# Attention over 16 samples on timelines of 30 slots that run on into the next sample's slots, with one statistics pass for two norms and the list clearing in the MLP stage

## The chip, the cores and the metric

One Trainium2 chip, one core. The metric is the device time of one execution in microseconds (us), the median of the runs. A core has five engines: TensorE (PE in the rows; PEld is its weight load), VectorE (DVE), ScalarE (ACT), GpSimd (POOL) and SyncE (SP), which here only issues DMAs.

## The reference

An early-fusion model on 16 samples. Each sample has 324 tokens of 192 values: 196 come from an image of 12 channels of 224x224, the other 128 are given as text. Two layers follow; the change touches only the first half of the first layer. Cut to that:

```python
h = concat(einsum('bcij,ce->bije', patch_sums(x), channel_weights), txt)   # 16 x 324 x 192
x0 = layernorm(h)                     # the norm around the block
xn = _ln(x0, ln1_g, ln1_b)            # the block's own norm of the same tokens
q, k, v = split(xn @ attn_qkv_w + attn_qkv_b)         # 12 heads of 16
ao = softmax(mask(q @ k.T * scale)) @ v               # window of 64 keys back
ao = ao @ attn_proj_w + attn_proj_b
q2, k2, v2 = split(xn @ ssm_qkv_w + ssm_qkv_b)        # elu + 1 on q2 and k2
so = causal_linear_attention(q2, k2, v2) @ ssm_out_w + ssm_out_b
so = _ln(so, ssm_ln_g, ssm_ln_b)
x2 = x0 + (ao + so) @ out_w + out_b
h = h + x2 + gelu(_ln(x2, lnm_g, lnm_b) @ mlp_w1 + mlp_b1) @ mlp_w2 + mlp_b2
h = h + mixture_of_16_experts(layernorm(h))           # and a second layer, unchanged
```

## The kernel before

The program is a row of stages; the first is `attention_stage` (one sample after the other), the second `mlp_stage` (the GELU MLP of every sample, from a copy of the normed tokens in DRAM, `hT_dram`), then routing, experts, a second mixer and its experts. The change is in the first two.

In the attention stage a sample's 324 tokens are 3 chunks of 108. A head pair of a chunk is a **unit**, 18 units (`U`) per sample. A unit is: `scores` on TensorE (a bf16 mask product L566 and two products L569 from stacked bf16 parts of q and k), `row_max` on VectorE (L581), `softmax_exp` on ScalarE (L589), `transpose_p` three units later on TensorE (L598, L601), `copy_pt` on ScalarE (L611), and for every two units `times_v` (L628) into the one bank `Ob`. After 6 units ScalarE copies `Ob` out (`take_o`, L639). The linear attention has 9 units: `ssm_scores` (L713), `ssm_mask` on VectorE (L723) into 3 buffers `ST`, `ssm_out` (L735 and L742) into the same bank `Ob`, with `take_o` after each three.

The order on every engine is written out by hand. An iteration b of the loop over samples has 33 numbered **slots**. In slot n the engines issue unit n of sample b (the linear units from slot 20) and side work that the table `AT` gives to the slot: the head of sample b+1 (`pool_x`, patch sums on VectorE, L347; `spread_x`; `embed`, L376; `tokens_take`, norms, `transpose_x`, L422; `project`, L441 and L445; ELU; the splitting of q, k, q2, k2 into three bf16 parts, `first_part` L481 and `second_part` L485 on ScalarE and `split` L490 and L492 on GpSimd) and the tail of sample b-1 (`turn_o` L645, `normalise`, `transpose_o` L762, `copy_oT` L770, `proj_o` L781 and L786, `transpose_so` L825, `add_z`, `out_proj` L844, `x2_hat`, `transpose_h` L879). Every engine works strictly in its order, and semaphores join them; a slot takes as long as the slowest engine needs. All units of sample b end inside iteration b. `turn_o` is in slots 17, 19, 23, 27, 30 and 0 of the next iteration, `embed` in 8, `project` in 18 to 22 and 24, `proj_o` in 3 and 4, `out_proj` in 11. Iterations 2 to 13 are a hardware loop of two samples each, so TensorE branches back every second sample.

The parts go to DRAM and come back stacked for the score products. SyncE does this in one order per iteration: `load_x` (half an image), `store_hT`, `clear_lists` (it writes zeros over 1/16 of the two token lists that later stages use), `stack_parts` of q and k (which waits for the 18 units, then stores both parts, then loads the stacks), `load_x` of the other half, `stack_parts` of q2 and k2. `first_part` of q2 and of k2 waits until the parts of q and of k, from the same buffer, have reached DRAM.

The norms: `tokens_stats` takes mean and variance of the 324 tokens, GpSimd raises the variance to the power -1/2 (L340), `tokens_x` writes the normed tokens X, `x_stats` takes the statistics of X again, GpSimd again gives the power, and `tokens_xhat` writes the twice normed tokens and adds the output bias to X (L410). `x2_hat` adds the MLP's second bias to H (L871).

## Time and profile before

| | us |
|---|---|
| Median of 3 runs | 3684.55 |
| Lowest and highest run | 3666.75, 3693.31 |
| The profiled execution | 3681.31 |
| Its span, first to last instruction | 3679.6 |
| Attention stage in the profile | about 0 to 1534 |
| MLP stage | about 1534 to 1739 |

A page of a profiled execution gives each engine's busy time. Slices show when; the chain of work that ended last shows what set the end of the program, here in its last stage. For a loop in the middle of the program the timeline, the waits and busy times by window have to be asked. A granted clock of 0.5 is TensorE at 1.2 GHz, and 1.00 is 2.4 GHz.

### The profile page before, as it was taken

How to read it: one execution, taken by the hardware profiler on the slowest of the kernel's cores; microseconds unless marked ns; L12 is line 12 of the kernel's file. 1: busy time of each engine (PE TensorE's matmuls, PEld its weight loads, DVE VectorE, ACT ScalarE, POOL GpSimd, SP SyncE). 2: the span in 40 equal slices, each digit the busy share in tenths (PEclk: the TensorE clock that was granted, in tenths of full speed). 3: DMA queues.
4: the chain of work that ended last, by engine and by line, in shares of the span. 5: the costliest groups of instructions: out<-in, count | busy, mean ns of one | idle time of the engine just before them, and what ended most of it. 6: DMA issues, size and time to landing. Idle time of an engine off the chain costs nothing. (4 is left out here: it accounts for less than half of the span.)

```text
span 3679.6 us, 60340 instructions
## 1 busy us (share of the span) xinstructions
PE 2941.1 (80%) x16617; PEld 2153.6 (59%) x16617; DVE 1635.1 (44%) x4704; ACT 1170.1 (32%) x2964; POOL 1039.2 (28%) x1132
## 2 busy tenths in 40 slices
PE   2788888888888889799526579987999747999977
PEld 1555555555555556588513358875666545677755
DVE  3455454555455454200751124436666461344433
ACT  1334333333333334222201136661212122344421
POOL 1111111111111111000127731227665127221156
PEclk9677666666666676799556679998999857999988
DMA  4655455555555454200112223332111212111123
GB/s 103 126 103 103 94 96 97 93 101 96 97 96 97 92 100 70 48 19 15 65 46 65 64 78 113 113 102 56 39 42 33 46 52 63 45 47 48 48 56 92
DMA packets 247958, 272.05 MB, mean 74 GB/s; under 512 B 63058, under 2 KB 230205, under 8 KB 244629
## 3 DMA queue, kind: packets, MB, share of 16 engines
q1 hardware_dynamic: 220118, 221.80, 28.6%
q0 software_dynamic: 27648, 47.90, 4.6%
q8 instruction: 95, 1.56, 0.2%
q14 instruction: 97, 0.79, 0.1%
HBM read 161.66 MB, written 107.84 MB: 73 GB/s over the span
## 5 line engine op out<-in xcount | busy, mean ns | idle before, releaser
L340 POOL TENSOR_TENSOR a_rstd<-a_bna,a_half 108x3 f32<-108x3 f32 x64 | 54.3, 854 | 839.1 <-DVE a_bna L329 839.1
L581 DVE TENSOR_REDUCE a_nmax<-a_S 108x2 f32<-108x342 f32 (+1 forms) x288 | 132.8, 465 | 280.2 <-PE a_S L569 273.3
L589 ACT ACTIVATE a_P<-a_S,a_nmax 108x171 f32<-108x171 f32 (+1 forms) x576 | 191.4, 386 | 174.4 <-DVE a_nmax L581 171.9
L611 ACT COPY a_PT<-a_T 108x342 f32<-108x342 f32 (+1 forms) x288 | 117.5, 408 | 325.4 <-PE a_T L601 294.5
L2004 POOL DMA_INDIRECT h_rows<-e_ys,h_pst x192 | 196.6, 1024 | 57.5 <-issue 56.5
L1566 POOL DMA_INDIRECT e_xs<-e0s_xst,e0s_pst x192 | 189.4, 986 | 64.3 <-issue 64.3
L441 PE MATMUL a_A<-a_xnT,a_w_qk 96*96 96x324 f32 x512 | 193.4, 533 | 9.2 <-DVE a_kT L466 7.0
L566 PE MATMUL a_S<-a_window,a_identb 108*108 108x342 bf16 (+1 forms) x288 | 123.8, 430 | 62.8 <-issue 30.0
L492 POOL TENSOR_TENSOR a_parts<-a_residue,a_parts 96x648 bf16<-96x648 f32 x64 | 90.3, 1410 | 262.8 <-ACT a_parts L485 262.8
L1782 POOL COPY e1x_w2b<-e_w 128x576 f32 x88 | 71.8, 816 | 306.7 <-PE e1x_y L1822 291.9
L347 DVE TENSOR_REDUCE a_pooled<-a_xin 84x14 f32<-84x896 f32 x128 | 136.6, 1072 | 28.2 <-DMA a_xin<-x 28.2
L598 PE MATMUL a_T<-a_ident,a_P 108*108 108x108 f32 x576 | 141.8, 341 | 0.9 <-ACT a_PT L611 0.6
L2127 PE MATMUL h_proj<-h_xT,y_w_in 96*96 96x324 f32 x384 | 119.4, 455 | 26.9 <-DVE h_conv L2153 26.3
L441 PEld LDWEIGHTS a_A<-a_xnT,a_w_qk 96*96 96x96 f32 x512 | 93.5, 196 | 76.0 <-issue 28.7
L1803 DVE TENSOR_TENSOR e1x_hid<-e1x_gate,e1x_silu 128x384 f32<-128x384 f32 x88 | 49.1, 558 | 194.3 <-PE e1x_gate L1791 194.3
L1782 POOL COPY e0x_w2b<-e_w 128x192 f32 x177 | 61.5, 348 | 252.4 <-PE e0x_y L1822 250.8
L1791 PE MATMUL e1x_up<-e1x_w1b,e1x_xT 96*128 96x384 f32 x352 | 129.5, 490 | 0.0
L1574 PE MATMUL e0s_tr<-e0s_ident,e0s_xst 108*96 108x108 f32 x96 | 21.0, 391 | 135.2 <-ACT e0s_xst L1551 135.2
L1791 PE MATMUL e1x_gate<-e1x_w1b,e1x_xT 96*128 96x384 f32 x352 | 128.3, 487 | 0.0
L723 DVE TENSOR_TENSOR a_ST<-a_S,a_causal 108x432 f32<-108x432 f32 x144 | 86.3, 601 | 83.9 <-PE a_O L742 82.4
L1112 PE MATMUL m_up<-m_hT,m_w 96*128 96x324 f32 x384 | 110.7, 447 | 14.3 <-DMA m_hT<-mlp_in 14.3
L569 PE MATMUL a_S<-a_stack 96*108 96x171 bf16 (+1 forms) x576 | 117.6, 301 | 0.0
(384 smaller groups left out, 7162.3 us busy)
## 6 DMA issues: line engine op xcount, KB each, us to landing
a_stack<-a_parts_dram SPq DMA_DIRECT2D x384, 121.5 KB, 5.0
a_xin<-x SPq DMA_DIRECT2D x32, 1176.0 KB
a_parts_dram<-a_parts SPq DMA_DIRECT2D x64, 364.5 KB, 3.8
e_xs<-a_zeros SPq DMA_DIRECT2D x16, 1062.0 KB, 10.6
e0x_xb<-e_xs SPq DMA_DIRECT2D x177, 96.0 KB, 1.9
e_ys<-e0x_yo SPq DMA_DIRECT2D x177, 96.0 KB, 1.6
e_xs<-a_zeros SPq DMA_DIRECT2D x16, 528.0 KB, 11.4
e1x_xb<-e_xs SPq DMA_DIRECT2D x88, 96.0 KB, 1.9
```

Source lines behind the costliest of these rows:

```text
L347: ins = dve.tensor_reduce(pooled4[:, t, n, :], xin[:].rearrange("p (k j w) -> p j k w", k=PATCH, j=NP)[:, :, 4 * n:4 * n + 4, :], AX.XY, A ...
L441: mm = pe.matmul(out[0:HD, 0:L], w[:, k, n * HD:(n + 1) * HD], xnT[:, k, :], start=k == 0, stop=k == 1)
L566: pe.matmul(out[0:TC, 0:2 * w], identb[:], masked(c), start=True, stop=False, skip_group_check=True)
L569: mm = pe.matmul(out[0:TC, e * w:(e + 1) * w], stack[0][:, i, k, c * TC:(c + 1) * TC], stack[1][:, i, k, ks:ks + w], start=False, stop=Tru ...
L581: dve.tensor_reduce(nmax[:, u % 3, :], Sb[u % 2][0:TC, 0:2 * w].rearrange("p (e k) -> p e k", e=2), AX.X, ALU.max, negate=True).then_inc(n ...
L589: ins = act.activation(P[u % 3][:, e, KW - w:KW], Sb[u % 2][0:TC, e * w:(e + 1) * w], ACT.Exp, bias=nmax[:, u % 3, e:e + 1])
L598: mm = pe.transpose(Tb[0:TC, e * TC:(e + 1) * TC], P[u % 3][:, e, TC:KW], ident[0:TC, 0:TC])
L1566: pool.indirect_dma_start(out=mx.xs, out_offset=bass.IndirectOffsetOnAxis(ap=pst[p][:, c, k:k + 1], axis=0), in_=xst[p][:, c, :], in_offse ...
L1782: pool.tensor_copy(w2b[q % 2][:], w2[:, bass.ds(e, 1), :, :].rearrange("p o f n -> p (o f) n")).then_inc(w_down_ok, 1)
L1791: mm = pe.matmul(out[:, 0:F], xT[q % 2][0:kx, k, :], w1b[q % 2][0:kx, k, at:at + F], start=k == 0, stop=k == 1)
L2004: pool.indirect_dma_start(out=rows[:, c, k, :], out_offset=None, in_=mx.ys, in_offset=bass.IndirectOffsetOnAxis(ap=pst[:, c, k:k + 1], axi ...
L2127: mm = pe.matmul(projb[n % 2][0:HD, 0:L], w_in[:, k, part * D + h * HD:part * D + (h + 1) * HD], xT[p][:, k, :], start=k == 0, stop=k == 1)
```

## The change

A sample now has a timeline of its own, counted from its first unit, and an iteration is 30 slots. What lies beyond slot 29 of a sample falls into the first slots of the next iteration, beside the first units of the next sample: `ssm_out` and its `take_o` are at `ssm_slot(m)`, 23, 24, 25, then 27, 28, 29, then 31, 32, 33 (slots 1, 2, 3 of the next). `in_slots` walks the slots; in each it issues units first, then side work, then outputs, and each time for samples b, b-1, b+1 and b+2. `embed` is in slot 7, the projections in 12, 13, 18, 20, 22 and 26, `turn_o` in 23, 24, 25, 27 and in 1 and 5 of the next iteration, `proj_o` in 10 and 11, `out_proj` in 16, `transpose_h` in 21.

The statistics are taken once: for tokens of variance v the variance of X is v/(v + EPS), so that the factor for the second norm is (v(1 + EPS) + EPS squared) to the power -1/2, and one GpSimd instruction gives both factors. VectorE writes only the twice normed tokens. X is written by three GpSimd instructions, and the MLP's bias is added to H by GpSimd.

SyncE stores each part as soon as it is split, apart from the stacking. The clearing of the lists is issued in the MLP stage after each sample's `load_h`, from a zero tile with a whole row per partition; before, each row was 12 copies of a shorter one.

```diff
-        half = sb("half", [TC, NC])
-        zeros = sb("zeros", [128, max(r.shape[0] for r in lists) * D // 128 // B // NH])
+        half = sb("half", [TC, 2, NC])
...
         def tokens_stats(dve, b):
             h = h3(b)
+            n = 9 * b + 1
...
+            dve.wait_ge(ln1_step, n + 3)
+            need(dve, x_done, 2 * b)
...
+            dve.tensor_scalar(spread_v[:, 0, :], bna[:, :, 1], EPS, None, ALU.add).then_inc(ln1_step, 1)
+            dve.tensor_scalar(spread_v[:, 1, :], bna[:, :, 1], 1.0 + EPS, EPS * EPS, ALU.mult, ALU.add).then_inc(ln1_step, 1)
+
+        def tokens_rstd(pool, b):
+
+            pool.wait_ge(half_ok, 1)
+            pool.wait_ge(ln1_step, 9 * b + 9)
+            pool.tensor_tensor(rstd[:], spread_v[:], half[:], ALU.pow).then_inc(rstd_in, 1)
+
+        def tokens_xhat(dve, b):
+            dve.wait_ge(rstd_in, b + 1)
             need(dve, A_full, AJ * (b - 1) + 3)
+            norm_apply(dve, xhat, h3(b), bna, rstd[:, 1, :], xhat_ok)
+
+        def tokens_x(pool, b, p):
+
+            pool.wait_ge(rstd_in, b + 1)
+            pool.wait_ge(A_free[0], (AJ // 2) * b + 1)
+            need(pool, H_ok, b - 1)
+            pool.tensor_tensor(X[p][:], h3(b), bna[:, :, 0].unsqueeze(2).to_broadcast([TC, NC, D]),
+                               ALU.subtract).then_inc(x_done, 1)
+            pool.wait_ge(x_done, 2 * b + 1)
+            pool.tensor_tensor(X[p][:], X[p][:], rstd[:, 0, :].unsqueeze(2).to_broadcast([TC, NC, D]),
+                               ALU.mult).then_inc(x_done, 1)
+            pool.wait_ge(x_done, 2 * b + 2)
+            pool.tensor_tensor(X[p][:], X[p][:], rows[:, OUT_B, :].unsqueeze(1).to_broadcast([TC, NC, D]),
+                               ALU.add).then_inc(x_ok, 1)
...
+        def parts_to_dram(sp, b, t):
+            sp.wait_ge(split_ok, 4 * b + t + 1)
+            sp.dma_start(parts_dram[t].rearrange("n p l -> p n l"), parts[t % 2][:]).then_inc(parts_out[t], 16)
+
         def stack_parts(sp, b, ts):
...
             need(sp, S_full, SJ * (b - 1) + U if 0 in ts else SJ * b)
             sp.sem_inc(stack_free, 1)
-            for t in ts:
-                sp.wait_ge(split_ok, 4 * b + t + 1)
-                sp.dma_start(parts_dram[t].rearrange("n p l -> p n l"), parts[t % 2][:]).then_inc(parts_out[t], 16)
...
+        def h_bias(pool, b):
+            pool.wait_ge(H_ok, b + 1)
+            pool.tensor_tensor(h3(b), h3(b), rows[:, MLP_B2, :].unsqueeze(1).to_broadcast([TC, NC, D]),
+                               ALU.add).then_inc(sum_ok, 1)
...
         SSM0 = U + 2
-        SLOTS = SSM0 + 9 + 4
...
+        SLOTS = 30
+
+        def ssm_slot(m):
+            return SSM0 + 3 + m + m // 3
...
+        def in_slots(b, p, phases):
+
+            for n in range(SLOTS):
+                for phase in phases:
+                    for of in (0, -1, 1, 2):
+                        if has(b + of):
+                            phase(n - of * SLOTS, b + of, p if of % 2 == 0 else 1 - p)
+
+        BEFORE, AFTER = -SLOTS, SLOTS
...
+            def side(n, q, p):
+                if n == BEFORE + 7:
+                    embed(pe, q)
+                if n == BEFORE + 11:
+                    transpose_x(pe, q)
+                for at, js in ((12, [3, 4]), (13, [5, 6]), (18, [7, 8]), (20, [9, 10]), (22, [11, 12]), (26, [13])):
+                    if n == BEFORE + at:
+                        project(pe, q, js)
+                for o, at in enumerate((23, 24, 25, 27, AFTER + 1, AFTER + 5)):
+                    if n == at:
+                        turn_o(pe, q, o)
...
+            def side(n, q, p):
+                if n == BEFORE + 9:
+                    tokens_rstd(pool, q)
+                if n == BEFORE + 19:
+                    tokens_x(pool, q, p)
+                for t, at in enumerate((14, 16, 20, 22)):
+                    if n == BEFORE + at:
+                        split(pool, q, p, t)
+                if n == AFTER + 12:
+                    out_rstd(pool, q, 0)
+                if n == AFTER + 18:
+                    out_rstd(pool, q, 1)
+                if n == AFTER + 21:
+                    h_bias(pool, q)
...
             if has(b + 2):
                 load_x(sp, b + 2, 0)
-            if has(b - 1):
-                store_hT(sp, b - 1)
-            if has(b):
-                clear_lists(sp, b)
             if has(b + 1):
-                stack_parts(sp, b + 1, (0, 1))
+                parts_to_dram(sp, b + 1, 0)
+                parts_to_dram(sp, b + 1, 1)
             if has(b + 2):
                 load_x(sp, b + 2, 1)
             if has(b + 1):
+                stack_parts(sp, b + 1, (0, 1))
+            if has(b - 1):
+                store_hT(sp, b - 1)
+            if has(b + 1):
+                parts_to_dram(sp, b + 1, 2)
+                parts_to_dram(sp, b + 1, 3)
                 stack_parts(sp, b + 1, (2, 3))
...
+        zeros = sb("zeros", [128, max(r.shape[0] for r in lists) * D // 128 // B])
...
+                sp.dma_start(dst, zeros[:, 0:n]).then_inc(cleared, 16)
...
-                samples(sp, load_h)
+                def one(sp, b, p):
+                    load_h(sp, b, p)
+                    clear_lists(sp, b)
+                sp.wait_ge(zeros_ok, 1)
+                samples(sp, one)
+                sp.wait_ge(cleared, 16 * B * len(lists))
```

The same is done for the VectorE and ScalarE orders: `pool_x` in 0 to 3 and 14 to 17, `spread_x` 5, statistics 8, `tokens_xhat` 10, `k_dve` 13, ELU 18 and 20, values 22 and 26, `first_part` 13, 15, 19, 21, `second_part` 14, 16, 20, 22, and for the sample before `so_take` and its statistics 11, `so_hat` 13, `add_z` 15, `add_x2` and its statistics 17, `x2_hat` 19.

## Rows read from the trace of the kernel before

**Rows 1.** The page: busy time and instructions of each engine; TensorE's granted clock in 40 slices.

```profile
PE 2941.1 (80%) x16617; PEld 2153.6 (59%) x16617; DVE 1635.1 (44%) x4704; ACT 1170.1 (32%) x2964; POOL 1039.2 (28%) x1132
...
PEclk9677666666666676799556679998999857999988
```

**Rows 2.** Timeline of TensorE: the first and the last of 13 starts of L376.

```profile
281.72 1.57 PE L376 MATMUL a_A<-a_cw,a_spread 84*108 84x192 f32 x8 [2.25 <-DVE a_spread L361]
...
1380.33 1.55 PE L376 MATMUL a_A<-a_cw,a_spread 84*108 84x192 f32 x8 [2.25 <-DVE a_spread L361]
```

**Rows 3.** Windows: engines' busy times, then granted clock, DMA share, GB/s.

```profile
281.70:1380.30 1098.60, 928.20 (x6072) 630.50 (x6072) 570.45 (x1561) 400.92 (x1021) 176.56 (x144) 0.67 0.53 97
641.50:651.80 10.30, 7.97 (x68) 6.31 (x67) 6.76 (x23) 4.95 (x16) 0.85 (x1) 1.00 0.21 48
651.80:689.30 37.50, 35.69 (x195) 24.17 (x194) 15.76 (x56) 15.16 (x39) 3.92 (x4) 0.50 0.40 71
689.30:709.80 20.50, 16.31 (x135) 10.15 (x133) 15.72 (x31) 6.00 (x11) 5.72 (x4) 1.00 0.21 54
709.80:720.00 10.20, 8.38 (x62) 5.18 (x62) 3.38 (x7) 2.30 (x5) 4.22 (x3) 0.50 1.12 159
709.80:733.70 23.90, 18.37 (x114) 12.40 (x115) 9.31 (x20) 7.29 (x20) 4.22 (x3) 0.50 0.95 166
1542.40:1739.00 196.60, 196.59 (x928) 163.23 (x929) 13.65 (x30) 52.17 (x97) 0.00 (x0) 0.98 0.07 18
```

**Rows 4.** Timeline of TensorE: one block of projections at either clock level.

```profile
679.89 4.63 PE L441 MATMUL a_A<-a_xnT,a_w_qk 96*96 96x324 f32 x8
...
693.62 2.42 PE L441 MATMUL a_A<-a_xnT,a_w_qk 96*96 96x324 f32 x8 [0.47 <-DVE a_kT L466]
```

**Rows 5.** Waits of TensorE, 200 to 1300 us: total, times, longest.

```profile
PE a_O L735 <- ACT a_O_sb L639: 38.3, 24, 3.6
PE a_S L566 <- issue: 30.0, 5, 7.0
PE a_A L376 <- DVE a_spread L361: 27.0, 12, 2.3
PE a_B L762 <- ACT a_oT L770: 24.9, 12, 4.0
PE a_B L645 <- ACT a_O_sb L639: 17.8, 12, 1.6
PE a_A L422 <- DVE a_xhat L333: 13.7, 12, 1.1
```

**Rows 6.** Timeline of ScalarE in slots 21 to 26 of one sample.

```profile
709.26 0.73 ACT L481 CAST a_parts<-a_k2T 96x648 bf16<-96x648 f32 x1 [5.11 <-DMA a_parts_dram<-a_parts]
...
710.53 0.42 ACT L639 COPY a_O_sb<-a_O 128x324 f32<-128x324 f32 x1
```

**Rows 7.** Timeline of SyncE's DMA queue at the same time.

```profile
706.13 6.19 SPq L507 DMA_DIRECT2D a_stack<-a_parts_dram  x12
```

**Rows 8.** Groups of VectorE by shape, 281.7 to 1380.3 us.

```profile
L333 DVE TENSOR_SCALAR a_X<-H,a_bna,a_rstd 108x192 f32 x36 | 11.5, 376 | 22.2 <-POOL a_rstd L340 22.2
...
L410 DVE TENSOR_TENSOR a_X<-a_X,a_rows 108x576 f32<-108x576 f32 x12 | 9.1, 759 | 0.4
```

**Rows 9.** Groups of GpSimd by shape, the same stretch.

```profile
L492 POOL TENSOR_TENSOR a_parts<-a_residue,a_parts 96x648 bf16<-96x648 f32 x48 | 67.7, 1411 | 204.2 <-ACT a_parts L485 204.2
```

**Rows 10.** Line L532 on VectorE: min/median/max ns, first and last start.

```profile
L532 DVE SCALAR_TENSOR_TENSOR a_q2T<-a_elu_e,a_q2T x32: 491/492/494, 75.6 to 1422.7; 96x324 f32<-96x324 f32 x32
L532 DVE SCALAR_TENSOR_TENSOR a_k2T<-a_elu_e,a_k2T x32: 725/960/1126, 78.3 to 1425.6; 96x324 f32<-96x324 f32 x32
```

**Rows 11.** DMA issues of the page: KB each, median us to landing.

```profile
e_xs<-a_zeros SPq DMA_DIRECT2D x16, 1062.0 KB, 10.6
...
e_xs<-a_zeros SPq DMA_DIRECT2D x16, 528.0 KB, 11.4
```

**Rows 12.** Timeline of TensorE at the start of the MLP stage.

```profile
1542.41 16.81 PE L1112 MATMUL m_up<-m_hT,m_w 96*128 96x324 f32 x48 [14.31 <-DMA m_hT<-mlp_in]
```

More of the change, by code:

```diff
@@ L404, in tokens_xhat @@
[L404 to L415 removed]
+            dve.wait_ge(ln1_step, n)
@@ new lines, in attention_stage, with units, outputs @@
+        BEFORE, AFTER = -SLOTS, SLOTS
+        def pe_iteration(pe, b, p):
+            def units(n, q, p):
+                if 0 <= n < U:
+                    scores(pe, q, p, n)
+                if n == U:
+                    transpose_k2(pe, q, p)
+                if SSM0 <= n < SSM0 + 9:
+                    ssm_scores(pe, q, p, n - SSM0)
+                if 0 <= n - 3 < U:
+                    transpose_p(pe, q, n - 3)
+            def side(n, q, p):
[9 more added lines that the diff above has]
+                        turn_o(pe, q, o)
+                if n == AFTER + 7:
+                    transpose_o(pe, q, [6, 7])
+                if n == AFTER + 8:
+                    transpose_o(pe, q, [8, 9])
+                if n == AFTER + 10:
+                    proj_o(pe, q, [10, 11])
+                if n == AFTER + 11:
+                    proj_o(pe, q, [12, 13])
+                if n == AFTER + 14:
+                    transpose_so(pe, q)
+                if n == AFTER + 16:
+                    out_proj(pe, q)
+                if n == AFTER + 21:
+                    transpose_h(pe, q)
+            def outputs(n, q, p):
+                if 0 <= n - 5 < U and n % 2:
+                    times_v(pe, q, p, (n - 5) // 2)
+                for m in range(9):
+                    if n == ssm_slot(m):
+                        ssm_out(pe, q, p, m)
+                if n == U + 1:
+                    states(pe, q, p)
+            in_slots(b, p, (units, side, outputs))
```

250 lines of the change are left out of this document (114 added, 136 removed).

## The prediction

> **What bounds the kernel now.** The page [rows 1] gives TensorE 80% of the span, far ahead of VectorE's 44%, and a granted clock of 6 to 7 tenths in the slices of the attention stage, 8 to 9 in the MLP stage behind it. So I looked first at one sample's length, then at the clock, then at the waits. The starts of L376 [rows 2] are 12 samples apart: (1380.33 - 281.72) / 12 = 91.6 us each. Windows [rows 3]: of those 1098.6 us TensorE is busy for 928.2, so 14.2 us per sample are idle. The next six windows cut one sample where the granted clock changes: 10.3 us at 2.4 GHz, 37.5 at 1.2, 20.5 at 2.4, 23.9 at 1.2. Busy at the high level are 7.97 + 16.31 = 24.3 us, at the low level 35.69 + 18.37 = 54.1. A block of eight projection matmuls takes 4.63 us at the low level and 2.42 at the high one [rows 4]. So TensorE bounds the stage, at a clock that is low two thirds of the time. VectorE is busy 570.45 / 12 = 47.5 us per sample, ScalarE 33.4, GpSimd 14.7 [rows 3]: each matters only where TensorE waits for it.
>
> The waits [rows 5] cover 1100 us, 12 samples: ssm_out for the copy of the O bank (38.3 us), the loop's jump back (30.0, in 5 places), embed for the spread patch sums (27.0), transpose_o for the copies of its banks (24.9), turn_o for the O copy (17.8), transpose_x for the twice normed tokens (13.7). The clock windows end next to two of them: the first high window at 651.8 behind embed's 2.25 us, the second at 709.8 inside the wait for the O bank. Why that wait is long: ScalarE had nothing to do before 709.26, because the part of k2 goes into the buffer of the part of k, whose way to DRAM was not over (5.11 us), and the O copy stood behind it and began at 710.53 [rows 6]. SyncE had issued the parts late, since it issues them only where it also stacks them, and spends 6.19 us on one lot of 12 loads [rows 7].
>
> **The change part by part.** The profiled execution took 3681.3 us, 3.2 under the median of 3684.55; the sum is made against 3681.3. I count 15 sample lengths in the stage (16 samples, of which the last has no successor's head beside it).
>
> Waits that go. ssm_out's wait for the O bank: between the groups of three linear units there is now an empty slot, with the last projection or the next sample's units in it, and ScalarE no longer stands behind the DRAM store, since the parts are issued when they are split. turn_o's: its first three moved behind the third O copy. embed's: spread_x is in slot 5, embed in 7, with the patch sums all done in slot 3. transpose_x's: the norm has 10, the transposes 11, and one GpSimd round trip is gone. transpose_o's: still in two neighbouring slots (7 and 8), but with a whole attention unit and embed between them, where before the slots were nearly empty. Together 38.3 + 27.0 + 24.9 + 17.8 + 13.7 = 121.7, over 12 is 10.1 us per sample [rows 5]. The jump back (2.5) stays.
>
> Waits that come. ST has three buffers, and ssm_mask of the seventh linear unit (slot 26) needs ssm_out of the fourth, now in slot 27. VectorE stands in that wait with the last values and a normalise behind it, and TensorE needs that mask's bank for the ninth ssm_scores in slot 28. scale_xn (slot 11) has only one unit before the projection in slot 12. No such wait is in the trace. Below, nothing; above, the 10.1 that went. The nearest row is turn_o's wait, 17.8 / 12 = 1.5 us [rows 5]; I take two of that size, 3.0. Net: -7.1 us per sample, ends -10.1 and 0.
>
> Clock. TensorE's work is the same, so the level at which it runs is the other term. Turning one busy low us into high saves 1 - 2.42 / 4.63 = 0.48 us in projections [rows 4]; I take 0.45, since the small matmuls of the units gain less. Without the wait in which it ends now, I expect the high stretch to hold through the last linear units: 8.38 busy us from 709.8 to 720.0, and some 2 more of that work behind them, are now low [rows 3]. 10 x 0.45 = 4.5 us per sample. For the rest two things I let cancel: embed no longer ends a high stretch, but the block that began it (proj_o, slot 3) now comes in slot 10. Ends: all high busy time lost, +24.3 x 0.8 = +19 us; 33 more low us made high, -15 us. I take -4.5.
>
> VectorE. It loses per sample three normalisations of 0.376, the add L410 of 0.759 and the add L871 of 0.752 [rows 8], three statistics of X (of the size of a normalisation, about 0.35 each), their aggregates and one small op: about 4.3 us of 47.5. On TensorE's path I cost this at nothing: TensorE has as much in hand in the slots, and what VectorE was late for (xhat, spread) is counted above. If that cover fails, at the high clock, it is worth up to 4.3.
>
> GpSimd. tokens_x is three instructions over 576 values per partition and h_bias one. L492 does 648 values in 1.41 us [rows 9], so 1.25 each, 5.0 us per sample, on an engine that has 76 us free. But tokens_x (slot 19, 3.8 us) stands ahead of the third split in GpSimd's order, ScalarE waits for that split's residue in second_part (slot 20), and behind that on ScalarE are first_part of k2 and the O copy of slot 22, which the first ssm_out needs in slot 23. Between the units and that O copy TensorE has two projection blocks and a share of the linear units, by [rows 4] 2 x 4.63 us at the low level and 2 x 2.42 at the high one; so at nothing, upper end 3.8 us per sample.
>
> A row speaks for more: the ELU op L532 takes 0.49 us for q2 and 0.73 to 1.13 for k2, always while GpSimd splits [rows 10]. The new GpSimd work lies in slots 19 to 22, beside both. If two such ops are stretched by 0.45 us, that is 0.9 us on VectorE per sample, with none of it on TensorE's path in my sum. The Trainium skill (SBUF — State Buffer, Who interferes with whom) says that VectorE and GpSimd share a port pair by an exclusive lock, where a VectorE op with two SBUF inputs against a GpSimd op that reads SBUF fully blocks until the other ends. By that rule the moved work is not free: up to 1.25 us for each of the four instructions, 5 us of VectorE's time, which would eat all the 4.3 it was relieved of. The trace agrees as far as the stretched k2 rows go, though these two ops have their second input in SBUF and most neighbours read PSUM; a blocked op beside the ELU would end in the GpSimd rival below.
>
> SyncE. Clearing leaves the attention stage: two issues per iteration and 1590 KB, landing in 10.6 and 11.4 us [rows 11]. Nobody waited for it there, so 0. The part stores move ahead of load_x of the second half, store_hT behind the first stacking: every store then waits for its own split only. Stacks of q and k are issued after slot 17 and needed 12 slots later; nothing on TensorE waited for a stack in the loop [rows 5], so 0. In the MLP stage a sample takes 196.6 / 16 = 12.3 us [rows 3] with DMA 7% busy; the clears (10.6 to 11.4 us, whole rows now) fit beneath it. Once, they don't: load_h of sample 1 is queued behind the clears of sample 0. TensorE starts at 1542.41 [rows 12] and wants sample 1 some 6 us later. I take +4 us once, ends 0 and +12; the zero fill ahead of load_h is in that.
>
> **Sum**: 15 x (-7.1 - 4.5) + 4 = -170. 3681.3 - 170 = 3511, and in terms of the median 3684.55 - 170 = 3515.
>
> **The rivals.** *High clock nearly throughout.* With the gaps gone and projections spread over slots 10 to 26, the clock rises once and stays until the jump back. For it: both high windows ended at a wait that goes. Against it: in the high stretch VectorE was busy for 15.7 of 20.5 us [rows 3], so TensorE would soon meet VectorE in slots 0 to 8, where patch sums run. 33 low us made high, 14.9, with 7.1, less 2 for VectorE: -20 us, times 15 plus 4: 3388.
>
> *GpSimd in the way.* The 3.8 us of tokens_x pass through ScalarE's second_part to the O copy and TensorE: 15 x (-11.6 + 3.8) + 4 = -113: 3572. For it: the chain above and the stretched k2 ops. Against it: the row's slots have slack at the low clock.
>
> *Nothing to be had.* The new waits in slots 26 to 29 and around the ELU equal the old, the clock share stays: 3665 to 3690.
>
> *Slower: the clock falls.* Before, blocks of 4.63 us stood nearly back to back (slots 18 to 21, hardly a unit between them), and the clock rose at 689.3 in the second. Now attention units part them. If a single block is not enough to raise the clock, high busy time is lost at 1 / 0.55 - 1 = 0.82 us for each. It decides once more than 7.1 / 0.82 = 8.7 of the 24.3 high us are lost. Half lost: +10.0 - 7.1 = +2.9 per sample, 3684.55 + 44 + 4 = 3732. Against it: the clock also rose at 641.5, behind proj_o's one block.
>
> **How the numbers follow.** Chances: forecast 0.50, high clock 0.17, GpSimd 0.18, nothing 0.08, clock falls 0.07. The likeliest gives 3515. The forecast's own spread, from new waits of 0 to 6 and a clock term of -10 to +1 us per sample, is 3400 to 3600. Leaving out half of the high-clock case below and the top two cases above gives 3390 to 3635. A measurement of this kernel tells about 1% from no change. Faster by over 1%: 0.50 + 0.17 + 0.18 = 0.85; within 1%: 0.08; slower: 0.07.
>
> **What the changed profile would show.** Starts of L376 about 80 us apart. Among TensorE's waits L735 for the O copy and L376 for spread under 1 us per sample, L566 for issue unchanged; a new wait of ssm_scores L713 for the mask of about 1 us. Granted clock over the loop 0.72 to 0.78 against 0.67, with high windows past slot 26. VectorE near 43 us per sample, GpSimd near 19. ScalarE's L481 no longer waits for the DRAM store. In the MLP stage one wait of a few us for load_h early on, and the same 12.3 us per sample after it. The prediction fails if the clock share moves by more than a tenth, if TensorE's waits add up to more than 10 us per sample, or if L735 or L645 still wait for ScalarE, now held by GpSimd's residue.

## The result and the profile after

The changed kernel takes 3315.53 us in the median (3303.04 to 3320.48) against 3688.93 beside it: ratio 0.902 (0.898 to 0.906; the two medians alone give 0.899), 373 us less by the medians. I had forecast 3515, range 3390 to 3635. The direction was right; the forecast gain of 170 us is less than half of the measured one. The profiled execution took 3303.04 us. Of a_gap1 and of b_fold below, one execution each was slower as a whole, at a lower clock (3485.15 and 3663.84 us), and is left out of their medians and ratios.

The page after, engines' busy time and TensorE's granted clock in 40 slices, for [rows 1]:

```profile
PE 2693.3 (82%) x16617; PEld 2014.3 (61%) x16617; DVE 1624.2 (49%) x4496; ACT 1164.4 (35%) x2964; POOL 1127.3 (34%) x1180
...
PEclk9678898998898799755667999799998578999978
```

The same 16,617 matmuls keep TensorE busy 248 us less, and most of the attention stage's slices of the clock read 8 or 9 where [rows 1] has 6. The work is the same, so I put the lower busy time down to the clock; the windows below let one check it.

Timeline of TensorE, two starts of embed (L367 now) ten samples apart, for [rows 2]:

```profile
244.95 1.49 PE L367 MATMUL a_A<-a_cw,a_spread 84*108 84x192 f32 x4
...
894.81 1.37 PE L367 MATMUL a_A<-a_cw,a_spread 84*108 84x192 f32 x6
```

That is 65.0 us per sample against 91.6, and no idle time before either. Windows over the ten samples, then over two samples cut where the clock changes, and the MLP stage, for [rows 3]:

```profile
244.95:894.81 649.86, 599.91 (x5063) 425.36 (x5061) 474.10 (x1170) 330.94 (x851) 200.60 (x150) 0.88 0.60 112
512.98:564.18 51.20, 47.42 (x435) 33.34 (x433) 39.49 (x99) 26.61 (x64) 20.05 (x15) 1.00 0.47 96
564.18:574.42 10.24, 10.17 (x75) 7.54 (x74) 7.74 (x19) 6.09 (x22) 0.00 (x0) 0.50 1.17 149
574.42:625.62 51.20, 46.02 (x420) 32.27 (x418) 38.34 (x96) 26.29 (x63) 20.07 (x15) 1.00 0.54 111
625.62:639.28 13.66, 12.59 (x87) 9.53 (x88) 9.30 (x21) 6.63 (x23) 0.00 (x0) 0.50 1.04 164
...
1163.90:1360.50 196.60, 196.53 (x936) 163.80 (x937) 13.73 (x30) 52.18 (x97) 0.00 (x0) 0.99 0.39 149
```

Read the first row against the first of [rows 3], per sample: TensorE busy 60.0 us where it was 928.20 / 12 = 77.4; idle (649.86 - 599.91) / 10 = 5.0 where it was 14.2. So of 26.6 us per sample, 17.4 are less busy time and 9.2 fewer waits. In the two samples cut, 10.2 and 12.6 busy us are at the low level, where 54 were; over the ten samples the clock of 0.88 means 15.6 us at the low level each, (1 - 0.88) x 2 x 65.0. Some 39 busy us less at the low level, at the 0.45 us saved for each that I had taken from [rows 4], are 17.6 us: the clock accounts for the whole 17.4. One high stretch fills most of a sample, where there were two short ones. VectorE is busy 47.4 us per sample, as before, ScalarE 33.1, GpSimd 20.1.

Waits of TensorE, 130 to 1150 us (15.7 samples): total, times, longest, for [rows 5]:

```profile
PE a_S L719 <- DVE a_ST L729: 22.5, 29, 0.8
PE a_S L572 <- issue: 18.4, 5, 3.8
PE a_S L572 <- DVE a_ST L729: 14.0, 20, 0.8
PE a_S L719 <- DVE a_state L705: 8.4, 14, 0.6
PE a_B L888 <- DVE a_X L324: 5.9, 2, 5.4
PE a_B L831 <- DVE a_so L324: 4.0, 1, 4.0
PE a_T L604 <- ACT a_PT L617: 2.5, 7, 0.8
```

All five waits that the prediction removed are gone, and none of the new ones in the loop but the jump back is over 0.9 us (L888 and L831 wait after the last sample's head). The new ones are for masks and for the kept states: (22.5 + 14.0 + 8.4) / 15.7 = 2.9 us per sample. The timeline of TensorE where the clock falls, at 564.18, has three of them in a row just before it; at the next fall, at 625.62, it has one and then the jump back, inside whose wait the clock falls:

```profile
560.25 0.40 PE L719 MATMUL a_S<-a_stack 96*108 96x108 bf16 x4 [0.73 <-DVE a_ST L729]
...
561.71 0.30 PE L572 MATMUL a_S<-a_window,a_identb 108*108 108x216 bf16 x1 [0.54 <-DVE a_ST L729]
...
562.95 0.30 PE L572 MATMUL a_S<-a_window,a_identb 108*108 108x216 bf16 x1 [0.85 <-DVE a_ST L729]
...
622.00 0.40 PE L719 MATMUL a_S<-a_stack 96*108 96x108 bf16 x4 [0.80 <-DVE a_ST L729]
...
626.62 0.42 PE L572 MATMUL a_S<-a_window,a_identb 108*108 108x216 bf16 x1 [3.70 <-issue]
```

VectorE by shape over the ten samples (count, busy us, mean ns), for [rows 8] and [rows 10], with two groups of the kernel before, over twelve samples, behind them; then VectorE's and GpSimd's timelines at one such instruction:

```profile
L538 DVE SCALAR_TENSOR_TENSOR a_k2T<-a_elu_e,a_k2T 96x324 f32<-96x324 f32 x20 | 35.9, 1793 | 0.7
L324 DVE TENSOR_SCALAR a_X<-a_X,a_bna,a_rstd 108x192 f32<-108x192 f32 x30 | 22.1, 789 | 0.0
L538 DVE SCALAR_TENSOR_TENSOR a_q2T<-a_elu_e,a_q2T 96x324 f32<-96x324 f32 x20 | 15.4, 772 | 0.7
```

```profile
L532 DVE SCALAR_TENSOR_TENSOR a_k2T<-a_elu_e,a_k2T 96x324 f32<-96x324 f32 x24 | 22.2, 927 | 0.8
L333 DVE TENSOR_SCALAR a_X<-a_X,a_bna,a_rstd 108x192 f32<-108x192 f32 x36 | 11.4, 374 | 0.0
```

```profile
548.91 3.10 DVE L538 SCALAR_TENSOR_TENSOR a_k2T<-a_elu_e,a_k2T 96x324 f32<-96x324 f32 x1
```

```profile
548.89 1.41 POOL L497 TENSOR_TENSOR a_parts<-a_residue,a_parts 96x648 bf16<-96x648 f32 x1 [2.39 <-ACT a_parts L490]
550.26 1.40 POOL L880 TENSOR_TENSOR H<-H,a_rows 108x576 f32 x1
```

The ELU step of k2, which took 0.73 to 1.13 us [rows 10] (0.49 for q2, of the same shape), lasts 3.10 here, and ends at 552.01, 0.35 us after the second of two GpSimd instructions has ended. The old means were 927 ns for k2T and 492 for q2T, and 374 for the norm of X2, which has GpSimd's new instructions beside it now (at 544.70 us, for one). So these three groups grew by 1.7 + 0.6 + 1.2 = 3.5 us per sample, and took back what VectorE was relieved of.

TensorE in the MLP stage starts 378 us earlier than in [rows 12]:

```profile
1163.97 15.48 PE L1196 MATMUL m_up<-m_hT,m_w 96*128 96x324 f32 x48 [14.20 <-DMA m_hT<-mlp_in]
```

Its 196.60 us window holds 196.53 busy: no stall for load_h. The two profiled executions differ by 378 us too, so the whole gain is the attention stage's.

### The profile page after: what moved, and what is told of

It reads as the page before. It is cut to its first block and busy times, and to the rows that moved or that the text cites. A ratio compares the mean times of both kernels' runs of the same rounds, so it can differ in the third digit from the quotient of the medians.

```text
span 3301.3 us, 60169 instructions
## 1 busy us (share of the span) xinstructions
PE 2693.3 (82%) x16617; PEld 2014.3 (61%) x16617; DVE 1624.2 (49%) x4496; ACT 1164.4 (35%) x2964; POOL 1127.3 (34%) x1180
## 5 line engine op out<-in xcount | busy, mean ns | idle before, releaser
L446 PE MATMUL a_A<-a_xnT,a_w_qk 96*96 96x324 f32 x512 | 166.2, 472 | 5.5 <-DVE a_q2T L535 3.4
L401 POOL TENSOR_TENSOR a_rstd<-a_spread_v,a_half 108x6 f32<-108x6 f32 x16 | 21.4, 1334 | 424.0 <-DVE a_spread_v L395 424.0
L572 PE MATMUL a_S<-a_window,a_identb 108*108 108x342 bf16 (+1 forms) x288 | 111.7, 388 | 43.7 <-issue 18.4
L338 DVE TENSOR_REDUCE a_pooled<-a_xin 84x14 f32<-84x896 f32 x128 | 136.5, 1072 | 11.4 <-DMA a_xin<-x 10.9
L2220 PE MATMUL h_proj<-h_xT,y_w_in 96*96 96x324 f32 x384 | 119.5, 456 | 27.1 <-DVE h_conv L2246 26.6
L604 PE MATMUL a_T<-a_ident,a_P 108*108 108x108 f32 x576 | 125.7, 307 | 4.2 <-ACT a_PT L617 2.6
L2533 POOL DMA_INDIRECT e_xs<-e1s_xst,e1s_pst x96 | 94.7, 986 | 79.1 <-ACT e1s_xst L2553 47.0
L1196 PE MATMUL m_up<-m_hT,m_w 96*128 96x324 f32 x384 | 109.4, 443 | 14.2 <-DMA m_hT<-mlp_in 14.2
L1868 DVE COPY e0x_w1b<-e_w 97x256 f32 x177 | 52.1, 294 | 136.3 <-issue 93.1
L446 PEld LDWEIGHTS a_A<-a_xnT,a_w_qk 96*96 96x96 f32 x512 | 83.4, 173 | 58.1 <-issue 8.9
```

The costliest lines, as they stand in the source:

```text
L338: ins = dve.tensor_reduce(pooled4[:, t, n, :], xin[:].rearrange("p (k j w) -> p j k w", k=PATCH, j=NP)[:, :, 4 * n:4 * n + 4, :], AX.XY, A ...
L446: mm = pe.matmul(out[0:HD, 0:L], w[:, k, n * HD:(n + 1) * HD], xnT[:, k, :], start=k == 0, stop=k == 1)
L572: pe.matmul(out[0:TC, 0:2 * w], identb[:], masked(c), start=True, stop=False, skip_group_check=True)
L604: mm = pe.transpose(Tb[0:TC, e * TC:(e + 1) * TC], P[u % 3][:, e, TC:KW], ident[0:TC, 0:TC])
L2220: mm = pe.matmul(projb[n % 2][0:HD, 0:L], w_in[:, k, part * D + h * HD:part * D + (h + 1) * HD], xT[p][:, k, :], start=k == 0, stop=k == 1)
```

## The experiments

Ratios are to the kernel before on the same chip, with 95% intervals. "A sample", "busy" and "clock" are of one profiled execution each: the mean over ten samples in the middle of the loop (twelve for the kernel before); busy is TensorE's. The kernel before took 3670.24 to 3688.93 us beside the different runs, so a difference between two variants' medians carries ten or twenty us from that alone; where it matters I go by the intervals.

```
run          median us  ratio (interval)          a sample  busy  clock
before       3688.93    1                           91.6    77.4  0.67
after        3315.53    0.902 (0.898 to 0.906)      65.0    60.0  0.88
b_fill       3674.53    1.000 (0.998 to 1.003)      90.4    76.0  0.82
b_fill2      3583.69    0.974 (0.967 to 0.982)      85.4    70.0  0.83
b_fold       3620.39    0.986 (0.979 to 0.993)         -     -     -
b_clear      3667.43    0.998 (0.995 to 1.001)      91.1    76.6  0.67
b_sp         3792.68    1.033 (1.029 to 1.036)      98.7    75.8  0.67
a_34         3335.84    0.907 (0.900 to 0.914)      67.2    59.2  0.88
a_twopass    3355.99    0.912 (0.908 to 0.916)      69.6    64.4  0.81
a_spread7    3361.26    0.914 (0.908 to 0.920)      67.9    62.9  0.83
a_gapL       3308.86    0.903 (0.898 to 0.908)      64.5    59.5  0.89
a_gapM       3318.41    0.904 (0.898 to 0.910)      65.0    59.2  0.89
a_gap0       3398.84    0.926 (0.922 to 0.931)      72.5    66.6  0.79
a_gap1       3435.19    0.936 (0.929 to 0.943)      72.6    66.4  0.79
a_gap5       3497.73    0.952 (0.948 to 0.957)      78.0    69.9  0.74
a_st4        3319.23    0.906 (0.900 to 0.910)      68.7    63.9  0.83
a_noempty    3285.28    0.893 (0.887 to 0.900)      65.3    59.6  0.88
c_best       3287.31    0.894 (0.891 to 0.898)      66.0    60.2  0.87
c_flat       3321.31    0.903 (0.900 to 0.906)      67.8    64.2  0.82
a_flat       3311.80    0.900 (0.894 to 0.907)      66.5    63.3  0.82
```

**Is it the clock, and do pauses set it?** My theory for the missing 13 us per sample: a pause of TensorE costs its own length and also the high stretch that it ends. First, pauses put into the changed kernel.

```diff
+                if n == BEFORE + 15:                       # TensorE
+                    pe.matmul(a_bank(pe, q, 7)[0:HD, 0:128], ...).then_inc(gap_a, 1)
+                    pe.wait_ge(gap_b, q + 1)
+                if n == BEFORE + 15:                       # GpSimd
+                    pool.wait_ge(gap_a, q + 1)
+                    pool.tensor_tensor(gap_t[:], rows[:, 0, :], rows[:, 1, :], ALU.add).then_inc(gap_b, 1)
```

a_gap1. 

> The changed kernel with a short forced pause of TensorE in slot 15 of every sample, in the middle of its high clock stretch: it waits there for one small GpSimd addition, some 0.6 to 1.2 us. Theory, that the clock and not the waits as such made most of the gain: a pause this short leaves the clock up, costs about itself, 16 x 0.6 to 1.2 = +10 to +20 us, and the granted clock over the loop stays at 0.88. Rival, that every us of waiting costs one us and the clock follows something else: the same here; the long pause tells them apart.

a_gap5 is the same with five additions. 

> The same pause with five GpSimd additions, some 2.5 to 3 us. Theory: the clock falls in slot 15 and rises again only in a dense block of slots 18 to 20, so the pause costs itself and 5 to 12 us of low clock at about half speed: per sample 2.7 + 3 to 6, together +90 to +140 us, and the granted clock falls from 0.88 to about 0.80. Rival: 2.7 x 16 = +43 us and the same clock.

Waits of TensorE, 130 to 1150 us, in a_gap1, then the same row of a_gap5:

```profile
PE a_O L636 <- POOL a_gap_t L1080: 27.0, 14, 2.0
```

```profile
PE a_O L636 <- POOL a_gap_t L1080: 64.9, 14, 4.8
```

Both pauses came out longer than planned, 1.93 and 4.6 us. I had expected the first to leave the clock up and to cost its own length; it missed by far. It added 120 us, 15 x 8.0, and in the ten samples 6.4 us each are more busy time for the same work, at a clock of 0.79. The other 2.7 us of pause added 63 us, 15 x 4.2 (5.4 per sample by the ten samples). So the first pause is the dear one, 8.0 us for 1.9; what follows still costs one and a half to two times its length. Two more place it elsewhere: a_gap0 waits for the addition at the end of slot 15, a_gapL and a_gapM have the pause in slot 4.

a_gap0. 

> The changed kernel with the same GpSimd addition as in the run with one addition, started in slot 15, but TensorE waits for it only at the end of that slot, after its times_v: the pause should be 1.0 to 1.4 us and not 1.93. Theory (each pause in the high stretch that is long enough to end it costs a whole low stretch, nearly whatever its length): 15 x 6 to 8, 3405 to 3435, high stretches cut near slot 15. Rival (a pause of about 1 us is bridged, as the waits of 0.5 to 0.8 us for masks are): its own length, 15 x 1 to 1.5, 3330 to 3345, clock 0.85 or more.

a_gapL. 

> The changed kernel with the same pause (TensorE waits for one GpSimd addition, 1.5 to 2 us) in slot 4, where the clock is low in most samples, and not in slot 15. Theory (a pause costs several times its length only where it ends a high stretch; in the low stretch it costs itself and at most delays the rise): 15 x 2 to 4 = 3345 to 3375. Rival (any pause of that length costs the same wherever it lies): 3425 to 3450, as in slot 15.

a_gapM. 

> The changed kernel with the pause of the run with one addition (a matmul that is not read, a GpSimd addition behind it, TensorE waits), placed in slot 4 and not in 15. In the run meant for this, TensorE's sequencer released the addition before its queued matmuls were done, and there was no pause (3309, no cost). Theory (a pause costs several times its length only where it ends a high stretch; in slot 4 the clock is low already): 15 x 2 to 4 = 3345 to 3375. Rival (any such pause costs a low stretch more, or delays the rise by as much): 3400 to 3450, as in slot 15.

Waits in the same stretch, a_gap0 and a_gapM:

```profile
PE a_S L574 <- POOL a_gap_t L1081: 24.1, 15, 1.7
```

```profile
PE a_S L574 <- POOL a_gap_t L1080: 10.6, 14, 0.8
```

a_gap0 paused 1.6 us and costs 83 us, 15 x 5.6; in the ten samples its clock and its sample length, 0.79 and 72.5 us, are those of a_gap1. Its own length alone would have been 24 us. a_gapL had no pause: it incremented the semaphore from TensorE's queue (without the matmul), and GpSimd was done before TensorE came to the wait; it tells only that the addition itself is free. a_gapM paused 0.76 us, since GpSimd stands idle in slot 4, and costs nothing that can be measured (+3 us, where its own length would be 11), less than the 30 to 60 expected. The clock is low there already: from 552 to 554 us, around such a pause, a window has 0.50. It differs from a_gap1 in place and in length, so these runs don't say which of the two spares it.

Then the other way round: the kernel before, with TensorE kept busy in the waits of embed and of the second O copy by matmuls that nobody reads.

```diff
+            fill(pe, a_bank(pe, b, 0), 10)     # in embed, ahead of its wait; 20 in b_fill
+                if c == 1:
+                    fill(pe, b_bank(pe, b, 3), 14)     # in ssm_out, ahead of its wait; 28 in b_fill
```

b_fill. 

> The kernel before, with matmuls of no use put into two of TensorE's waits: 20 small f32 ones before embed waits for the spread sums, 28 before ssm_out waits for the O bank; nothing else moves, and none of the waits goes. Theory: the clock stays up where it fell at 651.8 and 709.8, so the program gets faster although TensorE does more: -8 to -14 us per sample, 3470 to 3570, granted clock in the loop from 0.67 to about 0.80. Rival, that the gain of the change came from the waits alone: no change, or a few us slower.

b_fill2. 

> The kernel before with half as many idle matmuls in the same two waits, 10 and 14. In the first such run the 20 and 28 took 4.53 and 6.32 us per sample, 5 us more than the waits they stood in; these take 2.3 and 3.2, just the waits. Theory (the clock makes most of the gain): the rest of the sample runs as in that run, 90.4 us per sample less 5.4, so about 85 against 91.7: 15 x -6.7 = -100 us, 3570. Rival (waits alone): the waits are only filled and nothing is gained, 3670.

Windows of b_fill2 over ten samples, then the two low stretches of one sample:

```profile
279.24:1133.15 853.91, 700.00 (x5540) 496.54 (x5540) 472.14 (x1301) 333.05 (x850) 147.22 (x120) 0.83 0.55 104
598.60:612.20 13.60, 7.01 (x33) 5.73 (x34) 5.08 (x10) 4.04 (x13) 0.00 (x0) 0.50 0.78 156
636.10:656.60 20.50, 18.60 (x76) 11.86 (x76) 7.05 (x23) 9.08 (x22) 2.25 (x2) 0.50 0.52 92
```

Work without a use made the kernel 2.6% faster. The 24 fillers take 5.6 us of each 70.0, so the real work takes 64.4 where it took 77.4: 13 us per sample from the clock alone, with no part of the change in it. TensorE's idle time didn't shrink: 15.4 us per sample against 14.2, since other waits took the place of the filled ones. The low stretches of 37.5 and 23.9 us [rows 3] are 20.5 and 13.6 here. b_fill raised the clock as much (real work 64.3), but its fillers last 11.7 us, and that ate nearly all. The theory predicted b_fill2's time to 14 us; b_fill's I had missed by 100, since I had taken the fillers for shorter.

**Which part of the change did it?** One part at a time in the kernel before.

b_fold: one statistics pass, X and the H bias on GpSimd (the functions of the diff in the old slots). 

> The kernel before with one part of the change alone: one statistics pass for both norms, the normed tokens X and the bias of H by GpSimd; slots, SyncE's order and the clearing as before (X is written between the second and the third split). Theory: VectorE loses 4 us per sample, but TensorE's waits for it (spread sums, twice normed tokens) are set by slots, so only the 1.1 us wait for the normed tokens goes: -0 to -2 us per sample, 3640 to 3675. Rival, that the work taken from VectorE made a good part of the gain: -60 us or more. GpSimd rival: later splits, slower by up to 50 us.

b_clear: only the list clearing moved. 

> The kernel before with one part of the change: the lists are cleared in the MLP stage. Theory: nobody on TensorE's path waited for these stores: 3670 to 3700, the MLP stage's 12.3 us per sample unchanged. Rival (SyncE's 2 x 12 issues, 12.4 us per iteration, and the traffic delay the stores and stacks that ScalarE and TensorE wait for): the O bank's wait shrinks and the stage gains over 1%, below 3650.

b_sp: only SyncE's order, parts stored apart from stacking. 

> The kernel before with one part of the change: SyncE stores each part right after it is split, apart from the stacking. My prediction gave ssm_out's wait for the O bank (38.3 us in 12 samples) to this order: then that wait and ScalarE's wait for the part's buffer go, -3.2 us per sample and more with the clock that falls inside that wait, 3688 - 48 to -110 = 3580 to 3640. Rival (ScalarE waits because of the slots in which parts are split and copied; the store of k's part was issued 0.1 us after its split before, too): wait and time unchanged, 3670 to 3700.

b_fold brought 1.4%, some 52 us: more than the 0 to 30 of my theory and less than the 60 of the rival. b_clear brought nothing, as expected. b_sp was to gain 48 to 110 us and made the kernel 3.3% slower. Its waits of TensorE, 200 to 1300 us, and SyncE's queue in one sample:

```profile
PE a_S L567 <- DMA a_stack<-a_parts_dram: 135.0, 11, 13.1
PE a_O L736 <- ACT a_O_sb L640: 31.8, 22, 2.9
```

```profile
656.59 6.62 SPq L496 DMA_DIRECT2D a_parts_dram<-a_parts  x2
672.07 0.35 SPq L301 DMA_DIRECT2D a_xin<-x  x1
672.71 5.66 SPq L508 DMA_DIRECT2D a_stack<-a_parts_dram  x12
```

The O copy's wait is 2.9 us per sample where it was 3.2, so SyncE's order alone was not what held ScalarE: my reading of [rows 6, 7] fails. And the stacks of q now stand behind load_x, which waits for VectorE's patch sums until 672.07; the next sample's first scores wait 12.3 us for them. With the old slots the new order is a loss; with the new slots, where the patch sums are done earlier, TensorE has no such wait, in the changed kernel or in a_34.

Then the parts taken out of the changed kernel.

a_34: SLOTS = 34 in place of 30, so that no timeline runs over. 

> The changed kernel with 34 slots per iteration instead of 30: no sample runs over into the next one, everything else is kept. Theory: the last five slots then hold only linear outputs and TensorE waits there for masks and O copies, 2 to 4 us per sample, which also brings the clock down earlier: +5 to +9 us per sample, 3390 to 3450. Rival, that the run-over matters little and the order of the side work made the gain: +0 to +2 us per sample, up to 3345.

a_twopass: two passes on VectorE again, in the new slots. X is written before the sample before has added its own X from the same buffer, so that sum has the wrong X; the work is the same. 

> The changed kernel with the statistics undone: two passes on VectorE as before the change (statistics, X, statistics of X, xhat, and the H bias add on VectorE), all in the changed kernel's slots, X and its statistics in slot 9. The second round trip now lies between slot 9 and transpose_x in slot 11. Theory (4.3 us more on VectorE and a second round trip through GpSimd make transpose_x wait 1 to 3 us per sample, which ends a high stretch): 15 x 4 to 9 over the changed kernel, 3375 to 3450. Rival (TensorE has a unit's work in each slot that covers the chain; the gain is all slot order): 3310 to 3340.

a_spread7: spread_x back in slot 7. 

> The changed kernel with one thing put back: VectorE makes embed's spread patch sums in slot 7, as before the change, and no longer in slot 5, so that embed (slot 7) has to wait for them again, about 2 us per sample. Theory (a pause of TensorE in its high stretch costs several times its length, through the clock): like the pause of 1.9 us put into slot 15, which cost 8 us per sample, 15 x 5 to 8 = 75 to 120 us over the changed kernel, 3390 to 3435, granted clock in the loop 0.78 to 0.84. Rival (embed stands in the low stretch just before the clock rises, so its wait costs its own length or less): 15 x 0 to 2 = 3315 to 3345, clock unchanged at 0.88.

The run-over, which names the change, is worth about 20 us by the medians, and the intervals overlap; I had expected 75 to 135. Per sample a_34 is 2.2 us longer, all of it idle time, at the same clock of 0.88. So most of the gain is in what a_34 keeps: the order within a sample, together with the smaller parts. No run has the new order without them. a_twopass loses 40 us: less than my theory, more than the rival; 64.4 us busy say that it is clock again, and it has a wait of L776 for ScalarE of up to 1.7 us that the changed kernel hasn't. That this wait is the cause is not shown. a_spread7 loses 46 us, though the embed wait that I wanted to bring back is 2.0 us in all: one sample, from 437.2 to 523.7 us, takes 86.5 us at a clock of 0.62 with 4.3 us of waits in it, 3.5 of them the jump back, while most take 62 to 71. Its loss is clock too, but what set it off I can't name.

**What ends the high stretch that is left, and is there a better version?** Mask waits stood before each fall that I had cut, so a_st4 gives the masks four buffers.

```diff
-        ST = [sb(f"ST{i}", [TC, 4, TC]) for i in range(3)]
+        ST = [sb(f"ST{i}", [TC, 4, TC]) for i in range(4)]
```

a_st4. 

> The changed kernel with four ST buffers instead of three, so that the mask of a linear unit no longer waits for the output of the unit three before it. Theory: the high stretch of the changed kernel ends each sample at the three waits for the mask around slot 28 to slot 1 (0.73, 0.54 and 0.85 us). Without them 2.1 us per sample go, and the low stretch of 10 to 13 us behind them becomes high in every sample that has no jump back in it: -35 us for the waits and up to -40 for the clock, 3240 to 3290. Rival, that the clock falls there for another reason: -30 us at most and the clock unchanged.

Its waits of TensorE, 130 to 1150 us:

```profile
PE a_S L572 <- issue: 19.7, 5, 4.6
PE a_S L572 <- ACT a_P L595: 12.3, 19, 0.7
PE a_S L719 <- DVE a_ST L729: 9.9, 13, 0.8
PE a_S L719 <- DVE a_state L705: 8.4, 14, 0.6
PE a_S L572 <- DVE a_ST L729: 8.0, 10, 0.8
```

The masks' waits halved (36.5 to 17.9 us), waits for exponentials took their place (12.3), the idle time stayed (4.8 us per sample), and nothing was won, where I had expected 25 to 75 us.

a_noempty drops the empty slots (ssm_slot returns SSM0 + 3 + m), c_best adds the four buffers to it, c_flat writes its loop out, a_flat the changed kernel's.

a_noempty. 

> The changed kernel without the empty slot between the three groups of linear outputs (output m in slot 23 + m); the samples still run over into the next by two slots. Theory: TensorE waits again for the O copy before the fourth and the seventh output, 0.6 to 1.2 us each; 1.5 to 2 us per sample at two places close together are enough to end the high stretch early: +3 to +6 us per sample, 3360 to 3410. Rival: +1.5 us per sample and the clock as it was, 3340.

c_best. 

> The changed kernel without the empty slots between groups of linear units (3285 alone) and with four mask buffers in place of three (3319 alone, no gain). In the version without empty slots ssm_scores still waits 0.5 us per sample for a mask. Theory (the mask buffers do not bound it, the time follows the length of the high stretches): the same as without empty slots alone, 3270 to 3300. Rival (the two add up once ScalarE's copies are early): 3200 to 3260.

c_flat. 

> The changed kernel without the empty slots (3285 alone), and with the attention stage's loop of six turns of two samples written out, so that TensorE has no jump back (five waits of up to 3.8 us in the changed kernel, 16.5 us in all without empty slots). Theory (a pause of 3 us costs itself and, where it falls in or near a low stretch, little more): 3285 - 15 to -60 = 3225 to 3270, clock 0.87 or more. Rival (four times the instructions to fetch, waits appear in other places): 3285 or above.

a_flat. 

> The changed kernel with the attention stage's loop written out, all else as changed, so that TensorE's five waits for the jump back (18.4 us) go. Theory (as without empty slots, where the same edit gave +36 us: without the pause at the loop's end the high stretch ends elsewhere and the low stretches are longer): 3320 to 3360, low stretches of 20 us and more. Rival (the loss belongs to the version without empty slots, where TensorE waits for exponentials; here the 18.4 us are won): 3285 to 3300.

a_noempty is the fastest, 30 us under the changed kernel, where I had expected it 45 to 95 over; the intervals overlap by 0.002. The empty slots, to which I had given the end of the O wait, are not needed for it: in it L741 waits 0.6 us at most. c_best is the same, as expected. c_flat is 36 us slower than a_noempty, where I had expected 15 to 60 faster, and a_flat is level with the changed kernel, between my theory and its rival. Both save the jump back, and a_flat's window shows where the saving goes; behind it, one of its high stretches, and TensorE's timeline where that ends:

```profile
244.86:909.54 664.68, 633.35 (x5063) 449.32 (x5062) 460.78 (x1170) 332.64 (x851) 202.69 (x150) 0.82 0.57 108
572.40:620.20 47.80, 45.63 (x419) 32.24 (x418) 35.74 (x93) 26.23 (x62) 20.28 (x15) 1.00 0.58 121
```

```profile
618.74 0.40 PE L719 MATMUL a_S<-a_stack 96*108 96x108 bf16 x4 [0.80 <-DVE a_ST L729]
...
620.36 0.40 PE L572 MATMUL a_S<-a_window,a_identb 108*108 108x216 bf16 x1 [0.71 <-DVE a_ST L729]
...
621.51 0.42 PE L572 MATMUL a_S<-a_window,a_identb 108*108 108x216 bf16 x1 [0.58 <-DVE a_ST L729]
```

Idle fell to 3.1 us per sample from 5.0, busy rose to 63.3 from 60.0. TensorE waits less and runs lower; c_flat, with 3.6 us idle, too (0.82). a_st4 and c_best only exchanged waits, with 4.8 and 5.8 us idle. So less idle time in all is not more clock.

The high stretches in the changed kernel's loop are 51.2 us again and again, and none in the loop of any run here is over 54.6. It is not that they may last no longer. Behind the loop, in the last samples, one of c_best lasts 102.4 us, and it ends inside a wait of 4.0:

```profile
1022.00:1124.40 102.40, 94.68 (x938) 67.79 (x936) 62.63 (x184) 52.62 (x139) 23.70 (x18) 1.00 0.27 50
```

What the falls share is their place. In the changed kernel's loop and in a_flat's, from 290 to 960 us, eleven samples each end with a group of waits at the seam of two iterations, and each time the clock falls 2 to 5 us behind the start of that group. In the changed kernel the groups are by turns the three waits for masks (2.1 us together) and one such wait with the jump back (4.2 to 4.6), in a_flat the three at 620 us (2.1) or their like. The clock of a_34 falls at its seam as well, four times behind two waits of 1.4 us together. No version has a seam without waits or without the small matmuls of the linear units, so which of the two ends the high stretch is open; that the waits do is the likelier reading after a_gap0.

## Why the prediction was wrong

**The waits: right.** Removed 10.1, come 3.0, net 7.1 forecast; 9.2 measured, all five rows gone, 2.9 us of new ones, mostly for the masks, the place I had named. The 2.0 us beyond are the jump back, 18.4 / 10 = 1.8 per sample in place of 2.5, and small waits. My causes were right in part: b_sp and a_noempty show that neither SyncE's order alone nor the empty slots freed the O copy. The splits and copies have other slots now; that this did it is argued, not shown.

**The clock: the step that failed.** "I take -4.5" was one term mis-sized: -17.4 measured, outside the -10 to +1 that I had allowed it. I counted only the 10 low us right behind the O wait, and let two other effects "cancel" without a row for either. But the low stretch of 37.5 us behind embed's wait [rows 3] hung on the pauses too: with two of them filled, b_fill2 has 20.5 there and wins 13 us per sample, where the stretch behind the O wait alone could give 18.37 x 0.45 = 8.3. My own sign of failure, a clock share that moves by more than a tenth, came: 0.67 to 0.88. The rival with the high clock nearly throughout had this mechanism, and even it was too small: about 39 busy us changed level (54 low ones became 10 to 15), not 33, and VectorE, for which it charged 2 us, cost nothing. It was not right in all: the clock falls at the end of every sample, not only at the jump back. With 17.4 in the place of 4.5 my sum gives 15 x (-7.1 - 17.4) + 4 = -364, and the measured difference is -373. That it comes so near is in part luck. With both terms as measured it would be 15 x -26.6 = -399: the waits were forecast 2.1 us per sample too small, and the first samples gain less than the ten in the middle (the first three distances of embed shrank by 37 us together, 12 each). The chance of 0.17 for that rival was the misjudgement. The slices of the page and two windows that end at waits were evidence for it; my argument against, that VectorE would soon be met, did not hold: it was met (39.5 busy us of a 51.2 us stretch), in waits of under a microsecond.

**VectorE: wrong, without harm.** Forecast 43 us per sample, measured 47.4. Of the relief of 4.3, 3.5 went to instructions stretched beside GpSimd's new ones, where I had allowed 0.9; 0.7 I haven't placed. The rule of the Trainium skill that I had weighed (SBUF — State Buffer, Who interferes with whom: a VectorE instruction with two SBUF inputs contends with a GpSimd instruction that reads SBUF, and the shared ports are an exclusive lock) fits the 3.10 us row, which starts 0.02 us after GpSimd's and ends just behind its second. My sum by it, all 4.3 eaten, is nearly what came. The norm of X2, with one tensor as input, was stretched as well (374 to 789 ns), of which the rule as I gave it says nothing. No wait of TensorE in the ten samples is for one of these three groups; those for VectorE are for masks and states, 2.9 us per sample.

**GpSimd in the way: no.** TensorE has one wait of 0.6 us for an O copy in the whole stretch; the row for tokens_x in slots 19 to 22 has cover, as I had it, even at the high clock.

**SyncE and the MLP stage.** The attention stage's order costs nothing, as forecast, but only in the new slots: b_sp waits 12.3 us per sample for the stacks, and its sample is 7.1 us longer. The +4 us of load_h did not come. The clears, 5.2 and 5.8 us from issue to landing in place of 10.6 and 11.4, are over in time.

**Slower: the clock falls** did not happen. Its mechanism, high time lost at 0.8 us for each, is what a_gap1 then brought about.

## What to carry to other kernels

Where the granted clock changes within a stage, price a wait of TensorE by the low stretch behind it and not by its length: here 1.6 to 1.9 us in the high stretch cost 5.6 to 8.0. Before you judge a change by the waits that it removes, fill some of them with matmuls that nobody reads in the old kernel, no more than the waits hold: it tells in one run whether the clock is at stake, and twice as many hid it here. And test each reordering with the slots that it is made for, since the same order of SyncE was free in the one and cost 3.3% in the other.

## What the runs showed of the hardware

- The clock did more than the waits: TensorE's busy time for the same 506 instructions per sample went from 77.4 to 60.0 us.
- A pause of 1.6 us in slot 15, in the high stretch, cost 83 us over the kernel, 5.6 per sample. One of 0.76 us in slot 4, at the low clock, cost nothing that shows; place and length were not told apart.
- Short waits are not free because they are short: in the changed kernel's loop and in a_flat's the clock falls in each of eleven samples at the seam where waits stand together, in the least case three of 0.5 to 0.9 us, 2.1 in all. That they are the cause is not shown.
- Less waiting is not always more clock: in a_flat TensorE is busy 95% of the window at a mean clock of 0.82, in the changed kernel 92% at 0.88.
- A VectorE instruction that took 0.73 to 1.13 us before lasted 3.10 us beside two GpSimd instructions of 1.4.
